# A gated delta-rule recurrence: loading keys and queries instead of the state, and the gates projected together

## The chip, the cores and the metric

The kernel runs on one core of a Trainium2 chip. A core has five engines that work side by side: TensorE (PE; PEld is its weight load), VectorE (DVE), ScalarE (ACT), GpSimd (POOL) and SyncE (SP), which here only issues transfers. The time is the device time of one execution in microseconds (us); the median of three runs counts.

## What is computed

The reference is a block of two parts: a recurrent mixer on x of 8 sequences x 512 steps x 256 channels, and two layers of local attention with a feed-forward part. The change touches the mixer's recurrence alone. Cut to that:

```python
q, k, v = (silu(causal_conv4(x @ W.T)) for W in (Wq, Wk, Wv))    # 8 heads, keys of 64, values of 128
a = sigmoid(x @ Wa.T + ba)                                       # one gate per value channel
beta = sigmoid(x @ Wb.T + bb)
for t in range(512):                                             # S: [batch, head, 64, 128]
    err = k[t] @ S - v[t]
    S = a[t] * S - beta[t] * outer(k[t], err)
    o[t] = q[t] @ S
# then: normalise o, multiply by sigmoid(x @ Wg.T), project
```

## The kernel before

`recurrence` goes through the 512 steps in 16 windows of 32 steps (WT); a window is two chunks of 16 steps (CT, `at.m` is 0 or 1), and a chunk is four blocks of four steps (ST). Of the 64 states (8 sequences x 8 heads) two heads share one tile: `S` is [128 = 2 heads x 64 keys, 32 pairs, 128 values]. Inside a chunk the steps of a block are solved one after the other on VectorE (`dve_sub`), blocks are coupled through TensorE (`pe_cross`), and the state is touched once per chunk. The next window's projections, convolutions and activations are woven into the same chunks.

Each engine has its program written out by hand in `pe_chunk`, `act_chunk`, `pool_chunk` and `dve_chunk`, and runs it strictly in that order; semaphores join them. In one chunk TensorE does:

- `pe_project` of a slot: of the 24 tiles of a window (8 gates `a`, 4 `q`, 4 `k`, 8 `v`, each two matmuls into bank `P_PS[i % 2]`), four go in each of six slots, three slots per chunk. ACT empties a tile: a gate by Sigmoid (line 610), the others by Identity into `conv`. A tile of kind RAW is also copied, and VectorE then convolves the copy; for kind CONV VectorE reads the bank itself, which is free only after that.
- `pe_gq`, `pe_turn_w` (eight transposes of W) and `pe_cross`, three times over; between them `pe_k_rows` (transposed keys), `pe_turn_decay` and `pe_gram` (32 small matmuls of keys and queries).
- `pe_spread` puts the decay of the chunk into the eight state banks `S_PS`, VectorE multiplies them by the state (`dve_fade`), `pe_update` adds the chunk's outer products, and ACT (banks 0 to 5) and VectorE (6, 7) copy the banks back to `S`.
- `pe_state_read(r, b4)`: keys and queries of the next chunk against the new state, 8 matmuls a call, 64 a chunk. The weight is the state and what moves is 32 columns of `KQ`:

```python
mm = pe.matmul(XS_PS[r][hh][:, (c % 16) * 32:(c % 16) * 32 + 32], S[rows, c, :],
               KQ[rows, nxt.par, :, c, nxt.t0:nxt.t0 + CT], start=True, stop=True)
```

The result stands in `XS_PS[r]` with the values in the partitions, as VectorE needs it in `dve_start` (line 869), which scales the reads of half r = 0, then r = 1. The next chunk's first slot of projections may start when half 0 is scaled (`xs_used`), because both use the banks `P_PS`.

ACT runs `act_silu` after each block's convolutions, so it goes from Sigmoid to Silu and back in each slot. GpSimd computes decays for the next chunk in `pool_decays` (lines 781 to 791): products, three `end` factors (784 to 786), running products; behind it stands `pool_decay_w(at, 3)` (line 774), for which `pe_turn_w(at, 3)` waits. beta * k is made in place in `KQ` (`pool_beta_k`) from rows that a transfer has put there.

Of the kernel before, what the change touches and what calls it, by code (L numbers as in the profile page):

```python
# [238 lines left out]
def recurrence(nc, wq, wk, wv, wa, ba, cw_qk, cb_qk, cw_v, cb_v, ident, row_mask, xn_d, beta_d, betak_d, o_d):  # L239
# [25 lines left out]
    with ExitStack() as ctx:  # L265
# [92 lines left out]
        with nc.Block() as block:  # L358
            @block.sync
            def _(sp):  # L360
# [23 lines left out]
            def _(pool):  # L384
# [6 lines left out]
                pool.memset(end[:, :, :, :, :], 1.0).then_inc(zeroed, 1)  # L391
                init((pool, prod_ready, 4), (pool, kb_ready, 1), (pool, v_ready, 1), (pool, cross_ready, 1),
                     (pool, dec_ready, 1), (pool, c_ready, 4), (pool, w_decayed, 3), (pool, v_added, 3))
# [12 lines left out]

            @block.tensor
            def _(pe):
                init((pe, proj_done, NT), (pe, gq_done, 4), (pe, turned_w, 8), (pe, x_done, 3), (pe, upd_done, 3),
                     (pe, xs_done, 2), (pe, spread_done, 3), (pe, gram_done, 1), (pe, kt_done, 2))  # L410
# [1727 lines left out]
```

## Time and profile before

| | us |
|---|---|
| median of 3 runs (4394.09 to 4396.65) | 4394.43 |
| the profiled execution | 4392.73 |
| its span in the trace | 4390.9 |
| PE, PEld busy | 3690.7, 2616.0 |
| DVE, ACT, POOL busy | 2446.1, 1940.7, 1734.9 |
| recurrence, about 100 to 2085: PE busy of 1985 | 1742.54 |

The profile gives for each group of instructions its line, count and mean duration, for each engine what it waited for, and the clock that TensorE was granted (1.00 is 2.4 GHz). In the recurrence this clock is 0.78 on the mean, in the two stages behind it 0.93 and 0.92. A matmul in single precision shows as two records of PE and two of PEld, a transpose as one of each; a record's duration overlaps that of its neighbours, so rates are read from start to start.

### The profile page before, as it was taken

How to read it: one execution, taken by the hardware profiler on the slowest of the kernel's cores; microseconds unless marked ns; L12 is line 12 of the kernel's file. 1: busy time of each engine (PE TensorE's matmuls, PEld its weight loads, DVE VectorE, ACT ScalarE, POOL GpSimd, SP SyncE). 2: the span in 40 equal slices, each digit the busy share in tenths (PEclk: the TensorE clock that was granted, in tenths of full speed). 3: DMA queues.
4: the chain of work that ended last, by engine and by line, in shares of the span. 5: the costliest groups of instructions: out<-in, count | busy, mean ns of one | idle time of the engine just before them, and what ended most of it. 6: DMA issues, size and time to landing. Idle time of an engine off the chain costs nothing. (4 is left out here: it accounts for less than half of the span.)

```text
span 4390.9 us, 71805 instructions
## 1 busy us (share of the span) xinstructions
PE 3690.7 (84%) x24772; PEld 2616.0 (60%) x24772; DVE 2446.1 (56%) x4626; ACT 1940.7 (44%) x3961; POOL 1734.9 (40%) x1911
## 2 busy tenths in 40 slices
PE   4888888888888888888899689798987797878887
PEld 2777777777777777777788354545453543435353
DVE  4566666666665666665555655545452636454362
ACT  4555555455555555554444343434341524334241
POOL 1556555565555565555122422323230504132140
PEclk8777877778877788777899889899998898988988
DMA  4001000000000000000322301010002000000000
GB/s 153 18 28 28 28 28 26 4 28 28 28 28 28 28 28 28 28 15 23 134 97 98 94 1 20 1 20 1 10 1 72 11 1 30 1 30 1 20 1 15
DMA packets 127494, 138.14 MB, mean 31 GB/s; under 512 B 76929, under 2 KB 106769, under 8 KB 120593
## 3 DMA queue, kind: packets, MB, share of 16 engines
q1 hardware_dynamic: 127120, 133.29, 10.0%
q8 instruction: 219, 3.59, 0.3%
q14 instruction: 155, 1.26, 0.1%
HBM read 92.10 MB, written 41.17 MB: 30 GB/s over the span
## 5 line engine op out<-in xcount | busy, mean ns | idle before, releaser
L1523 PE MATMUL f_mm<-f_wqkv,f_X 128*128 128x512 f32 x768 | 361.9, 617 | 95.0 <-ACT f_qk_all L1742 46.0
L1626 PE MATMUL f_mm<-f_cen,f_w 128*128 128x512 f32 x768 | 351.5, 618 | 30.8 <-ACT f_cen L1807 21.5
L1891 POOL TENSOR_TENSOR f_PR<-f_PR,f_rinv 128x1024 f32<-128x1024 f32 (+1 forms) x128 | 214.9, 1679 | 307.1 <-DVE f_rinv L1977 305.9
L858 DVE SCALAR_TENSOR_TENSOR r_conv<-r_p,r_cw,r_conv 128x256 f32<-128x256 f32 x612 | 286.1, 481 | 56.1 <-ACT r_conv L625 41.4
L1523 PEld LDWEIGHTS f_mm<-f_wqkv,f_X 128*128 128x128 f32 x768 | 142.4, 196 | 282.1 <-issue 186.6
L1626 PEld LDWEIGHTS f_mm<-f_cen,f_w 128*128 128x128 f32 x768 | 150.7, 198 | 234.7 <-issue 199.6
L1784 ACT ACTIVATE f_PR<-f_sim,f_nmax 128x256 f32<-128x256 f32 (+1 forms) x512 | 221.8, 445 | 145.3 <-DVE f_nmax L1959 128.4
L768 POOL TENSOR_TENSOR r_XO<-r_XO,r_V 128x256 f32<-128x256 f32 x96 | 66.8, 723 | 550.3 <-DVE r_XO L869 550.3
L1867 POOL TENSOR_TENSOR f_qk_all<-f_qk_all,f_sqr_rot 128x1024 f32<-128x1024 f32 x64 | 150.2, 2348 | 335.2 <-DVE f_sqr_rot L1933 335.2
L453 PE MATMUL r_t<-r_id,r_W 128*128 128x128 f32 x1024 | 156.4, 301 | 120.8 <-POOL r_W L774 79.3
L1882 POOL TENSOR_TENSOR f_X<-f_x_next,f_X 128x1024 f32<-128x1024 f32 x16 | 30.3, 1895 | 541.1 <-SPq L1684 309.1
L495 PEld LDWEIGHTS r_p<-r_KQ,r_S 64*128 64x128 f32 x2112 | 230.5, 327 | 15.0 <-issue 15.0
L495 PE MATMUL r_p<-r_KQ,r_S 64*128 64x32 f32 x2112 | 238.9, 398 | 0.0
L1959 DVE TENSOR_REDUCE f_nmax<-f_sim 128x4 f32<-128x1024 f32 (+1 forms) x128 | 139.6, 1091 | 167.0 <-PE f_sim L1553 158.9
L651 ACT ACTIVATE r_w_rows<-r_t 128x512 f32<-128x512 f32 x256 | 140.8, 596 | 206.1 <-PE r_t L453 204.4
L495 PE MATMUL r_g<-r_KQ,r_S 64*128 64x32 f32 x2112 | 231.6, 397 | 0.0
L495 PEld LDWEIGHTS r_g<-r_KQ,r_S 64*128 64x128 f32 x2112 | 229.3, 330 | 0.0
L2032 DVE SCALAR_TENSOR_TENSOR f_hid<-f_mm,f_b,f_gel 128x512 f32<-128x512 f32 x96 | 72.1, 751 | 270.4 <-PE f_mm L1626 240.6
L469 PE MATMUL r_x<-r_cross,r_w_rows 128*128 128x64 f32 x1536 | 191.1, 278 | 29.0 <-ACT r_w_rows L651 29.0
L453 PEld LDWEIGHTS r_t<-r_id,r_W 128*128 128x128 f32 x1024 | 122.1, 152 | 155.2 <-POOL r_W L774 113.4
L1840 ACT ACTIVATE f_gel<-f_mm,f_b 128x512 f32<-128x512 f32 x96 | 66.0, 687 | 329.4 <-PE f_mm L1626 329.3
L426 PE MATMUL r_p<-r_xn_w,r_wa 128*128 128x256 f32 x544 | 173.4, 459 | 44.4 <-PEq L358 25.6
(217 smaller groups left out, 9277.7 us busy)
## 6 DMA issues: line engine op xcount, KB each, us to landing
g_o_in<-o_d SPq DMA_DIRECT2D x18, 1024.0 KB, 5.9
r_bt<-beta_d SPq DMA_DIRECT2D x17, 1024.0 KB, 6.5
o_d<-r_V SPq DMA_DIRECT2D x16, 1024.0 KB, 4.5
r_KQ<-betak_d SPq DMA_DIRECT2D x34, 256.0 KB, 5.1
r_xn_w<-xn_d SPq DMA_DIRECT2D x18, 256.0 KB, 5.8
g_xn_in<-xn_d SPq DMA_DIRECT2D x18, 256.0 KB, 2.8
x_d<-g_x SPq DMA_DIRECT2D x17, 256.0 KB, 3.5
xf_d<-g_xf SPq DMA_DIRECT2D x17, 256.0 KB, 2.1
```

Of the source, the lines that this page charges most:

```text
L426: mm = pe.matmul(P_PS[i % 2][:, 0:B * (hi - lo)], w_sb[:, k, n * P:(n + 1) * P], xn_w[:, par, k, :, lo:hi], start=(k == 0), stop=(k == KC ...
L453: mm = pe.transpose(T_PS[half][:, i * P:(i + 1) * P], W[:, 4 * g:4 * g + 4, :, :].rearrange("p c h s -> p (c h s)"), id_sb[:, :])
L469: mm = pe.matmul(flat(j % 2).rearrange("p (k h n) -> p h k n", k=2, h=2)[:, :, :, g * 16:(g + 1) * 16], w_rows[:, g, :], cross[:, j - 1, : ...
L495: mm = pe.matmul(XS_PS[r][hh][:, (c % 16) * 32:(c % 16) * 32 + 32], S[rows, c, :], KQ[rows, nxt.par, :, c, nxt.t0:nxt.t0 + CT], start=True ...
L651: nc.scalar.activation(w_rows[:, 4 * half:4 * half + 4, :], T_PS[half][:, :].rearrange("p (g n) -> p g n", g=4), ACT.Copy)\
L858: ins = dve.scalar_tensor_tensor(out=conv[:, s, :, :], in0=src[:, :, tap:tap + WT], scalar=c_w[:, cc, tap:tap + 1], in1=conv[:, s, :, :], ...
L1523: m = pe.matmul(b.ps[:, :], X[:, u, k, off:off + P], w_qkv[:, k, kind * INNER:(kind + 1) * INNER], start=(k == 0), stop=(k == KC - 1))
L1626: m = pe.matmul(b.ps[:, :], w_1[:, k, col:col + P], cen[:, u, k, :], start=(k == 0), stop=(k == KC - 1))
L1784: nc.scalar.activation(PR[:, k % 4, h4, lo:], b.ps[:, hh, i, lo:], ACT.Exp, bias=nmax[:, k % 2, h4:h4 + 1], accum_out=rsum[:, k % 2, h4:h4 ...
L1867: own.order(pool.tensor_tensor(r, r, rot.rearrange("p (h d) -> p h d", d=D), ALU.add), s["rot_used"], n(it, TT, i + 1))
L1891: pool.tensor_tensor(pr, pr, ri, ALU.mult).then_inc(s["scaled"], 1)
L1959: own.order(dve.tensor_reduce(nmax[:, k % 2, :], b.ps[:, :, :, lo:].rearrange("p a b n -> p (a b) n"), AX.X, ALU.max, negate=True), s["max ...
```

## The change

The state read turns its operands round. `KQ` is laid out so that the 16 keys and 16 queries of a pair and chunk stand side by side; they are the weight (64 x 32), and the state moves (128 columns). Each result has 32 partitions, the column quarter `b4` of the array, and lands in the new `R_PS`. ACT (three banks) and VectorE (`dve_read`, one bank) copy the four result banks of a chunk to `reads`, which lies over unused `coef` entries, and `pe_turn_read` transposes them, eight transposes per half, into the banks where they were before. A lone transpose stands ahead of each half's reads.

The slots now hold 7, 3, 3, 7, 2 and 2 tiles, with four gates at the front of slots 0 and 3 and the bank named per tile. The block-diagonal copy of keys goes behind `act_out(0)`. The three `end` factors are computed in `pool_ends` at the end of the chunk, in one buffer instead of two. beta goes to a buffer of its own, `btk`. In the diff, "..." marks what is left out: declarations, the unpacking of the fourth entry of a tile, index changes of `KQ` in `pe_gram`, `act_silu` and `pool_products`, and the fill ahead of the loop.

```diff
-    SLOT = ((("a", 0, GATE), ("q", 0, RAW), ("k", 0, CONV), ("k", 1, CONV)),
-            (("a", 1, GATE), ("q", 1, RAW), ("k", 2, CONV), ("k", 3, CONV)),
-            (("a", 2, GATE), ("v", 0, RAW), ("q", 2, CONV), ("q", 3, CONV)),
-            (("a", 3, GATE), ("v", 5, RAW), ("v", 1, CONV), ("v", 2, CONV)),
-            (("a", 4, GATE), ("a", 5, GATE), ("v", 3, CONV), ("v", 4, CONV)),
-            (("a", 6, GATE), ("a", 7, GATE), ("v", 6, CONV), ("v", 7, CONV)))
+    SLOT = ((("a", 0, GATE, 0), ("a", 1, GATE, 1), ("a", 2, GATE, 0), ("a", 3, GATE, 1),
+             ("q", 0, RAW, 0), ("k", 0, CONV, 1), ("k", 1, CONV, 0)),
+            (("q", 1, RAW, 0), ("k", 2, CONV, 1), ("k", 3, CONV, 0)),
+            (("v", 0, RAW, 0), ("q", 2, CONV, 1), ("q", 3, CONV, 0)),
+            (("a", 4, GATE, 0), ("a", 5, GATE, 1), ("a", 6, GATE, 0), ("a", 7, GATE, 1),
+             ("v", 5, RAW, 0), ("v", 1, CONV, 1), ("v", 2, CONV, 0)),
+            (("v", 3, CONV, 0), ("v", 4, CONV, 1)),
+            (("v", 6, CONV, 0), ("v", 7, CONV, 1)))
...
-        KQ = sb("KQ", [P, 2, 2, NC_, WT])
+        KQ = sb("KQ", [P, 2, NC_, MCH, 2, CT])
+        btk = sb("btk", [P, NC_, WT])
...
+        reads = coef[:, 2:4, :, :, :].rearrange("p j n k x -> p (j n k x)")[:, 0:1024].rearrange("p (h n) -> p h n", h=2)
+        R_PS = ((G_PS[:, 0, :], G_PS[:, 1, :]), (T_PS[0][:, :], T_PS[1][:, :]))
...
-                if i >= 2 and TILES[i - 2][2] == CONV:
-                    pe.wait_ge(conv_done, at.w(NCONV, CONV_OF[i - 2] + 1))
+                same = [o for o in range(i) if TILES[o][3] == bank]
+                if not same:
+                    pe.wait_ge(conv_done, at.w(NCONV, NCONV, back=1))
+                elif TILES[same[-1]][2] == CONV:
+                    pe.wait_ge(conv_done, at.w(NCONV, CONV_OF[same[-1]] + 1))
                 else:
-                    pe.wait_ge(proj_used, at.w(NT, i - 1))
+                    pe.wait_ge(proj_used, at.w(NT, same[-1] + 1))
...
                 if j == 0 and half == 0:
-                    pe.wait_ge(s_act, at.n(6, 6, back=1))
+                    pe.wait_ge(read_act, at.n(3, 3, back=1))
                 elif j == 0:
-                    pe.wait_ge(s_dve, at.n(2, 1, back=1))
+                    pe.wait_ge(read_dve, at.n(1, 1, back=1))
...
-        def pe_state_read(pe, at, r, b4):
+        def pe_state_read(pe, at, r):
             nxt = at.next()
-            if b4 == 0 and r == 0:
+            if r == 0:
                 pe.wait_ge(kb_ready, nxt.w(1, 1))
                 pe.wait_ge(act_done, nxt.w(NCONV, Q_DONE))
-            if b4 == 0 and r == 1:
                 pe.wait_ge(c_copied, nxt.n(4, 2))
-            if b4 == 0:
-                pe.wait_ge(s_act, at.n(6, 2 * r + 2))
-            copied_s(pe, at, 4 * r + b4)
+                copied_s(pe, at, 3)
+            else:
+                pe.wait_ge(kt_copied, nxt.n(2, 2))
+                copied_s(pe, at, 5)
+                copied_s(pe, at, 7)
+            pe.transpose(R_PS[r][0][:, 0:P], id_sb[:, :], id_sb[:, :])
             for i in range(4):
-                c = 16 * r + 4 * i + b4
-                for hh in range(2):
-                    rows = slice(64 * hh, 64 * hh + 64)
-                    mm = pe.matmul(XS_PS[r][hh][:, (c % 16) * 32:(c % 16) * 32 + 32], S[rows, c, :],
-                                   KQ[rows, nxt.par, :, c, nxt.t0:nxt.t0 + CT], start=True, stop=True)
-            if b4 == 3:
-                mm.then_inc(xs_done, 1)
+                for b4 in range(4):
+                    c = 16 * r + 4 * i + b4
+                    for hh in range(2):
+                        rows = slice(64 * hh, 64 * hh + 64)
+                        mm = pe.matmul(R_PS[r][hh][32 * b4:32 * b4 + 32, i * P:(i + 1) * P],
+                                       KQ[rows, nxt.par, c, nxt.m, :, :].rearrange("p k t -> p (k t)"), S[rows, c, :],
+                                       start=True, stop=True)
+            mm.then_inc(read_done, 1)
+
+        def pe_turn_read(pe, at, r):
+            pe.wait_ge(read_act, at.n(3, r + 2))
+            if r == 1:
+                pe.wait_ge(read_dve, at.n(1, 1))
+            for hh in range(2):
+                for i in range(4):
+                    mm = pe.transpose(XS_PS[r][hh][:, i * P:(i + 1) * P], reads[:, hh, i * P:(i + 1) * P], id_sb[:, :])
+            mm.then_inc(xs_done, 1)
...
             pe_update(pe, at, (2, 3))
-            pe_state_read(pe, at, 0, 0)
-            pe_state_read(pe, at, 0, 1)
+            pe_state_read(pe, at, 0)
             pe_update(pe, at, (4, 5, 6, 7))
-            pe_state_read(pe, at, 0, 2)
-            pe_state_read(pe, at, 0, 3)
-            for b4 in range(4):
-                pe_state_read(pe, at, 1, b4)
+            pe_turn_read(pe, at, 0)
+            pe_state_read(pe, at, 1)
+            pe_turn_read(pe, at, 1)
...
+        def act_read(act, at, r):
+            act.wait_ge(read_done, at.n(2, r + 1))
+            act.wait_ge(xs_done, at.n(2, r + 2))
+            for hh in range(2 - r):
+                nc.scalar.activation(reads[:, hh, :], R_PS[r][hh], ACT.Copy).then_inc(read_act, 1)
...
-            act_block_diag(act, own, at)
             act_project(act, nwin, slot)
             act_coef(act, at, 2)
             act_w(act, at, 0)
             act_out(act, at, 0)
+            act_block_diag(act, own, at)
             act_silu(act, nwin, group)
             act_project(act, nwin, slot + 1)
...
-            for f in range(6):
+            for f in range(4):
                 act_state(act, at, f)
+            act_read(act, at, 0)
+            for f in (4, 5):
+                act_state(act, at, f)
+            act_read(act, at, 1)
             act_silu(act, nwin, group + 3)
...
-            own.later(pool.tensor_copy(e[:, :, :, 2], a[:, :, :, 3]))
-            own.later(pool.tensor_tensor(e[:, :, :, 1], a[:, :, :, 2], a[:, :, :, 3], ALU.mult))
-            own.later(pool.tensor_tensor(e[:, :, :, 0], a12[:, cp, :, :], a[:, :, :, 3], ALU.mult))
...
+        def pool_ends(pool, own, at):
+            pool.wait_ge(w_ready, at.n(4, 4, back=1))
+            a = Aw[:, at.par, :, :, at.t0:at.t0 + CT].rearrange("p h c (j t) -> p (h c) j t", t=ST)
+            own.later(pool.tensor_tensor(end[:, :, :, 1], a[:, :, :, 2], a[:, :, :, 3], ALU.mult))
+            own.later(pool.tensor_copy(end[:, :, :, 2], a[:, :, :, 3]))
+            pool.tensor_tensor(end[:, :, :, 0], a12[:, at.cp, :, :], a[:, :, :, 3], ALU.mult).then_inc(end_ready, 1)
...
-            kb = KQ[:, at.par, 0, :, :]
-            pool.tensor_tensor(kb, kb, Kw[:, at.par, :, :], ALU.mult).then_inc(kb_ready, 1)
+            halves = lambda x: x.rearrange("p c (m t) -> p c m t", m=MCH)
+            pool.tensor_tensor(KQ[:, at.par, :, :, 0, :], halves(btk[:, :, :]), halves(Kw[:, at.par, :, :]), ALU.mult)\
+                .then_inc(kb_ready, 1)
...
             pool_coef(pool, own, nxt, 1)
+            pool_ends(pool, own, nxt)
...
+            if j == 0:
+                dve.wait_ge(end_ready, at.n(1, 1))
...
+        def dve_read(dve, at):
+            dve.wait_ge(read_done, at.n(2, 2))
+            dve.wait_ge(xs_done, at.next().n(2, 1))
+            dve.tensor_copy(reads[:, 1, :], R_PS[1][1]).then_inc(read_dve, 1)
...
             for f in (6, 7):
                 dve_state(dve, at, f)
+            dve_read(dve, at)
             dve_conv(dve, own, nwin, group + 3, 1)
...
-                        sp.wait_ge(gq_done, At(it, wq_ * MCH).n(4, 1))
+                        sp.wait_ge(kb_ready, at.w(1, 1))
                         for hh in range(2):
-                            sp.dma_start(KQ[64 * hh:64 * hh + 64, 1 - wq_, 0, :, :].rearrange("p c t -> p (c t)"),
+                            sp.dma_start(btk[64 * hh:64 * hh + 64, :, :].rearrange("p c t -> p (c t)"),
```

On TensorE, at the end of an even chunk: before, the reads (L495) stand among the updates (L546); `r_p`, `r_g`, `r_t` and `r_x` are the PSUM banks.

```order
L546 MATMUL r_g<-r_w_rows,r_k_rows 128x128 x8
L489 REGISTER_ALU
L477 REGISTER_ALU
L495 MATMUL r_p<-r_KQ,r_S 128x32 x16
L546 MATMUL r_x<-r_w_rows,r_k_rows 128x128
L546 MATMUL r_t<-r_w_rows,r_k_rows 128x128 x2
```

The same place after, from the update of banks 2 and 3 (L567) on, with the waits of the read (L486) and the lone transpose (L501):

```order
L567 MATMUL r_g<-r_w_rows,r_k_rows 128x128 x8
L486 ISA
L501 MATMUL r_g<-r_id 128x128
L507 MATMUL r_g<-r_S,r_KQ 32x128 x32
L567 MATMUL r_x<-r_w_rows,r_k_rows 128x128
L567 MATMUL r_t<-r_w_rows,r_k_rows 128x128 x2
...
L567 MATMUL r_x<-r_w_rows,r_k_rows 128x128
L518 MATMUL r_p<-r_id,r_coef 128x128 x8
L486 REGISTER_ALU
L501 MATMUL r_t<-r_id 128x128
L507 MATMUL r_t<-r_S,r_KQ 32x128 x32
L518 MATMUL r_g<-r_id,r_coef 128x128 x8
```

All 32 reads of a half now stand together and wait for all four state banks of that half; the transposes of half 0 stand behind the second update, those of half 1 at the very end.

On VectorE, at the end of an even chunk, before: two state copies, then two convolutions, then the scaling of half 0.

```order
L918 COPY r_S<-r_t 128x4x128
L918 COPY r_S<-r_x 128x4x128
L852 REGISTER_ALU
L856 REGISTER_ALU
L858 SCALAR_TENSOR_TENSOR r_conv<-r_raw,r_cw,r_conv 128x256 x3
```

The same place after; L963 is the copy of a result bank in `dve_read`.

```order
L958 COPY r_S<-r_t 128x4x128
L958 COPY r_S<-r_x 128x4x128
L962 REGISTER_ALU
L963 COPY r_coef<-r_t 128x512
L890 REGISTER_ALU
L894 REGISTER_ALU
L896 SCALAR_TENSOR_TENSOR r_conv<-r_raw,r_cw,r_conv 128x256 x3
L890 REGISTER_ALU
L894 REGISTER_ALU
L896 SCALAR_TENSOR_TENSOR r_conv<-r_raw,r_cw,r_conv 128x256 x3
```

The two convolutions have moved behind a copy that waits for the last read of TensorE.

## Rows read from the trace of the kernel before

**Rows 1.** The line that starts each chunk's solves: count, shortest, median, longest ns, first and last start.

```profile
L885 DVE TENSOR_TENSOR r_x<-r_x,r_V x32: 432/433/433, 142.9 to 2019.0; 128x256 f32<-128x256 f32 x32
```

**Rows 2.** Waits of the recurrence: who waited for whom, us in total, times, longest.

```profile
DVE r_x L869 <- PE r_g L495: 151.3, 30, 5.3
PEld r_t L453 <- POOL r_W L774: 111.5, 31, 5.2
...
PEld r_p L426 <- ACT r_A L610: 79.6, 60, 1.6
```

**Rows 3.** VectorE in order of time: start, us, instruction, count, idle before and releaser.

```profile
991.60 0.50 DVE L869 TENSOR_TENSOR r_x<-r_g,r_dec_c 128x128 f32<-128x128 f32 x2 [5.32 <-PE r_g L495]
...
1039.82 0.68 DVE L918 COPY r_S<-r_x 128x512 f32<-128x512 f32 x1
1040.41 2.95 DVE L858 SCALAR_TENSOR_TENSOR r_conv<-r_raw,r_cw,r_conv 128x256 f32<-128x256 f32 x6
...
1049.57 0.50 DVE L869 TENSOR_TENSOR r_x<-r_g,r_dec_c 128x128 f32<-128x128 f32 x2 [4.80 <-PE r_g L495]
...
1059.58 0.62 DVE L892 TENSOR_TENSOR r_x<-r_x,r_dec 128x384 f32<-128x384 f32 x1 [1.68 <-PE r_x L469]
...
1067.28 2.68 DVE L858 SCALAR_TENSOR_TENSOR r_conv<-r_raw,r_cw,r_conv 128x256 f32<-128x256 f32 x3
1069.98 0.62 DVE L892 TENSOR_TENSOR r_x<-r_x,r_dec 128x384 f32<-128x384 f32 x1
...
1080.16 0.57 DVE L892 TENSOR_TENSOR r_x<-r_x,r_dec 128x384 f32<-128x384 f32 x1 [2.39 <-PE r_x L469]
...
1111.60 0.50 DVE L869 TENSOR_TENSOR r_x<-r_g,r_dec_c 128x128 f32<-128x128 f32 x2 [5.31 <-PE r_g L495]
```

**Rows 4.** TensorE in order of time, at the end of an even chunk.

```profile
1033.50 3.62 PE L495 MATMUL r_p<-r_KQ,r_S 64*128 64x32 f32 x32
1037.05 0.57 PE L546 MATMUL r_x<-r_w_rows,r_k_rows 32*128 32x128 f32 x1
...
1039.07 3.63 PE L495 MATMUL r_p<-r_KQ,r_S 64*128 64x32 f32 x32
1042.51 7.02 PE L495 MATMUL r_g<-r_KQ,r_S 64*128 64x32 f32 x64
```

**Rows 5.** Stretches: length, busy us of each engine, PEclk, DMA share, GB/s.

```profile
1028.40:1033.50 5.10, 5.10 (x57) 4.88 (x57) 2.66 (x6) 1.86 (x4) 5.10 (x7) 0.51 0.01 3
...
1042.50:1049.40 6.90, 6.90 (x66) 6.89 (x66) 2.23 (x6) 2.85 (x4) 0.00 (x0) 0.50 0.01 2
```

**Rows 6.** TensorE in order of time: forms and idle stretches elsewhere in the window.

```profile
1001.43 1.08 PE L426 MATMUL r_p<-r_xn_w,r_wa 128*128 128x256 f32 x4
...
1017.89 0.76 PE L529 MATMUL r_x<-r_KQ,r_bd_k 128*32 128x32 f32 x64
...
1027.09 1.06 PE L453 MATMUL r_t<-r_id,r_W 128*128 128x128 f32 x8 [1.78 <-DVE r_W L902]
...
1055.17 0.92 PE L434 MATMUL r_g<-r_prod,r_ones 64*128 64x384 f32 x4
...
1057.57 1.97 PE L469 MATMUL r_x<-r_cross,r_w_rows 128*128 128x64 f32 x16 [0.46 <-ACT r_w_rows L651]
...
1088.45 1.97 PE L453 MATMUL r_t<-r_id,r_W 128*128 128x128 f32 x8 [4.95 <-POOL r_W L774]
```

**Rows 7.** ACT in order of time: state copies, and a table load.

```profile
1033.62 1.08 ACT L670 ACTIVATE r_S<-r_g 128x512 f32<-128x512 f32 x2 [2.08 <-PE r_g L546]
...
1058.28 1.28 ACT L646 ACT_TABLE_LOAD   x1
```

**Rows 8.** GpSimd in order of time, in the odd chunk: end factors, decay of W.

```profile
1081.19 0.67 POOL L784 COPY r_end<-r_A 128x256 f32<-128x256 f32 x1
...
1082.46 0.84 POOL L786 TENSOR_TENSOR r_end<-r_a,r_A 128x256 f32<-128x256 f32 x1
...
1086.81 1.59 POOL L774 TENSOR_TENSOR r_W<-r_W,r_dec 128x768 f32<-128x768 f32 x1
```

More of the change, by code:

```diff
@@ L294, in recurrence @@
         a12 = sb("a12", [P, 2, N_, NSUB])
-        end = sb("end", [P, 2, N_, NSUB, ST])
+        end = sb("end", [P, N_, NSUB, ST])
         S = sb("S", [P, NC_, DV])
@@ L323, in recurrence @@
                              "c_copied", "o_copied", "s_act", "halo_done"))
-        dt_copied = sem("dt_copied")
+        end_ready, dt_copied, read_done, read_act, read_dve = (sem(n) for n in ("end_ready", "dt_copied", "read_done", "read_act", "read_dve"))
         prod_ready, kb_ready, v_ready, cross_ready, dec_ready, c_ready, w_decayed, v_added = (sem(n) for n in (
@@ L390, in _ @@
                 pool.memset(dec_e[:, :, :, :], 0.0)
[L391 removed]
+                pool.memset(end[:, :, :, :], 1.0).then_inc(zeroed, 1)
                 init((pool, prod_ready, 4), (pool, kb_ready, 1), (pool, v_ready, 1), (pool, cross_ready, 1),
[L393 removed]
+                     (pool, dec_ready, 1), (pool, end_ready, 1), (pool, c_ready, 4), (pool, w_decayed, 3), (pool, v_added, 3))
             @block.vector
@@ L409, in _ @@
                 init((pe, proj_done, NT), (pe, gq_done, 4), (pe, turned_w, 8), (pe, x_done, 3), (pe, upd_done, 3),
-                     (pe, xs_done, 2), (pe, spread_done, 3), (pe, gram_done, 1), (pe, kt_done, 2))
+                     (pe, xs_done, 2),  (pe, spread_done, 3), (pe, gram_done, 1), (pe, kt_done, 2))
         def pe_project(pe, at, slot):
             par = at.par
-            for i in range(4 * slot, 4 * slot + 4):
-                kind, n, mode = TILES[i]
+            for i in range(SLOT_AT[slot], SLOT_AT[slot + 1]):
+                kind, n, mode, bank = TILES[i]
                 w_sb = {"q": w_q, "k": w_k, "v": w_v, "a": w_a}[kind]
@@ L603, in act_project @@
             par = at.par
-            for i in range(4 * slot, 4 * slot + 4):
-                kind, n, mode = TILES[i]
+            for i in range(SLOT_AT[slot], SLOT_AT[slot + 1]):
+                kind, n, mode, bank = TILES[i]
                 act.wait_ge(proj_done, at.w(NT, i + 1))
-                ps = P_PS[i % 2]
+                ps = P_PS[bank]
                 if mode == GATE:
@@ L628, in conv_column @@
         def conv_column(i):
-            kind, n, mode = TILES[i]
+            kind, n, mode, bank = TILES[i]
             return {"q": 0, "k": HP, "v": 2 * HP}[kind] + n
@@ L635, in act_silu @@
                 i = TILE_OF[ci]
-                kind, n, mode = TILES[i]
+                kind, n, mode, bank = TILES[i]
                 act.wait_ge(conv_done, at.w(NCONV, ci + 1))
@@ L980, in _ @@
                 for r in range(2):
-                    for b4 in range(4):
-                        pe_state_read(pe, BEFORE, r, b4)
+                    pe_state_read(pe, BEFORE, r)
+                    pe_turn_read(pe, BEFORE, r)
                 with pe.Fori(0, NW // 2) as it:
@@ L1039, in _ @@
                     dve_conv(dve, own, FILL, group)
+                dve_read(dve, BEFORE)
                 own.restart()
```

29 lines of the change are left out of this document (18 added, 11 removed).

## Prediction

> **What bounds the kernel now.** I read the waits of the recurrence stage first, then the start times of its chunks, then the engines in order of time for one window (two chunks), and last the granted clock. The change touches only the recurrence: 32 chunks of 60.5 us, (2019.0-142.9)/31 in [rows 1]. In the list of waits the reader is to see three long ones, each once per chunk or window: VectorE waiting for TensorE's state reads (151.3 us), TensorE waiting for GpSimd's decay of W (111.5 us), TensorE waiting for the gates' sigmoid (79.6 us) [rows 2]. TensorE is the spine: each chunk is project, turn W, cross, three times over, then spread, update and state read, and VectorE's solves lie between them.
>
> I call the first chunk of a window even, the second odd, and T the start of VectorE's scaling of the second half of the reads. T is 991.60, 1049.57 (odd) and 1111.60 [rows 3]; 1049.57-991.60 = 58.0 and 1111.60-1049.57 = 62.0 (about 2 us of that is the loop's branch, once in four chunks).
>
> **End of a chunk (term 1).** Let U be the end of update (2, 3), 1033.5, where the reads start. Before, U is followed by 16 reads (3.6 us), update (4..7) (2.0), 16 reads (3.6), 32 reads (7.0) [rows 4], so T is U + 16.07, and only PE works in it. A read costs 7.02/32 = 0.22 us and takes two records; the weight is 64x128, the moving side 32 columns, and the granted clock is 0.50 throughout (1.2 GHz) [rows 5]. The Trainium skill, TensorE: Matmul & The Clock Gate, section "LDWEIGHTS (loading the stationary operand)", has the load cost go with the columns of the weight, not its rows; by it 128 columns at 1.2 GHz would be an estimated 107 ns, and the rows' 7.02/64 = 110 ns per record agree. That is what the swap would remove.
>
> After, a read loads 32 columns and moves 128, in 8 array tiles (2 row halves x 4 column quarters), 4 reads in each tile per half of the state. The trace has no such form. Nearest row: update (4..7), 128 moving columns, 4 matmuls in each of 4 tiles, 2.0 us at clock 0.50 [rows 4, 5]. Four column tiles do run side by side: the gram block is 32 matmuls (64 records) in 0.76 us [rows 6]. I take X = 2.0 us for 32 reads. Bounds: 1.0 (the same at full clock) and 4.0 (row halves one after the other); the far end is 7.0 (nothing gained). Added: two lone transposes (0.25 each) and 16 transposes of results (1.97 per 8 cold, 1.06 warm [rows 6]), three ACT copies (1.08 for two [rows 7]) and one DVE copy (0.68 [rows 3]), all of them waited for.
> The new order after U, even and odd alike: ACT copies states 2 and 3, PE waits, 1.3; lone transpose and read 0, 2.3 (U+3.6); update (4..7) 2.0 (U+5.6; the copies of read 0 lie under it); 8 transposes 2.0 (U+7.6; the copies of states 4 to 7 lie under them); read 1, 2.3 (U+9.9); copies of read 1, 0.8 (U+10.7); 8 transposes 2.0 (U+12.8).
> - Odd chunk: T at U+12.85 instead of 16.07: -3.2. VectorE scales the first half meanwhile (1.5).
> - Even chunk: two convolutions (2.95) stand behind dve_read on VectorE's queue. Before they lay under the reads [rows 3]. Now: U+10.7 + 2.95 + 1.5 for scaling the first half = U+15.15: -0.9 only. TensorE's first projection waits for that too.
>
> **Seven tiles in the first slot (term 2).** The three gates put first cost 3 x 0.92 = 2.8 us of TensorE (a tile is four records; 1.08 less the drain) [rows 6] between T and cross 1. Before, the second solve starts at T+10.0 (1059.58) with VectorE idle in front of it, so it moves to T+12.85 in both chunks.
>
> **What comes back (term 3).** Slots 2 and 3 lose a gate each in the even chunk, two in the odd one, and four of six table loads per chunk (1.28 each [rows 7]); the wait for the sigmoid goes.
> - Even: turn_w 3 starts at T+35.5 (1027.09 [rows 6]); with 4.9 for the last solve, worked out below, a stage is (35.5-4.9)/3 = 10.2, bound by TensorE. Stage 1 loses a tile (0.9) and the sigmoid wait (79.6/60 = 1.3 [rows 2]), but ACT's block-diagonal copy and the one table load left (1.28) now stand ahead of its projection work, and TensorE waits for that: -0.6 in all. Stage 2 goes down to what solve, turn, copy and cross take by themselves, 8.4 (below): -1.8. With +2.8 the fourth solve and turn_w 3 start 0.4 late.
> - Odd: stage 1 is bound by VectorE: from 1059.58 the solve and three convolutions run to 1069.96, the next solve starts at 1069.98, no idle time; 10.4 less 2.95 and 2.68 for the convolutions leaves 4.8 for a solve, 4.9 with its handover [rows 3]. Stage 1 stays 10.4. Stage 2 was 10.2; now solve 4.9, turn 1.1, first copy 0.46, cross 1.97: 8.4 [rows 6]. The fourth solve starts at T+31.7 (12.85+10.4+8.4; before T+30.6, 1080.16), W is ready at T+36.6. Before, turn_w 3 started at T+38.9 after 4.95 us idle, because of GpSimd [rows 6]. GpSimd loses three "end" instructions here, 0.67+0.67+0.84 = 2.2 [rows 8] (the middle one stands in no row and is taken as the first); its decay of W, done at T+38.8 (1086.81+1.59), is then ready by T+36.6, or sooner, as the window's last tile comes earlier. They come back behind pool_coef at the chunk's end, and the first solve of the next chunk waits for them (end_ready); behind them on GpSimd's queue stand only the products for gq 2, and both have the whole of U to T for it, so I put them at nothing; uncovered they would cost 2.2. So turn_w 3 at T+36.7: -2.2, and with 1.5 us idle instead of 4.95 it runs warm, -0.7 up to U.
>
> **The clock in the odd chunk (term 4).** After the gram block TensorE has nothing until W of the third solve: idle from about T+25.0 to T+28.3, then transposes. The trace has 4.95 us idle, after which the clock is at 0.50, and 1.78 us idle plus 1.06 us of transposes, after which the updates run at 0.51 [rows 5, 6]. 3.3 us plus transposes lies between and stands in no row. If the clock falls here, turn, cross, gq and spread run at half speed and turn_w 3 ends 3.7 us later; I give it one in two: +1.85 per window.
> The Trainium skill, same page, section "Part 4: PE-mode transpose", says that transposes do not count as work for the clock. By that rule the stretch without other matmuls is 4.9 us, as long as the one after which the clock fell; the even chunk's fall with transposes in it agrees. The sum would be rival 2's.
>
> **Sum.** Even: +0.4 - 0.9 = -0.5. Odd: -2.2 - 0.7 - 3.2 + 1.85 = -4.25. A window: -4.75 us; 16 windows: -76 us. The profiled execution took 4392.73 us (span 4390.9): 4392.7 - 76 = 4316.7; the median of the runs is 1.7 above it: 4318 us. Everything else costs nothing: the strided writes and reads of KQ have the same element counts and GpSimd and ACT wait there; btk's transfer is the same 256 KB, issued after kb_ready, a chunk before use.
>
> **Rivals.**
> 1. *The clock rises during the reads.* Read 0 and update (4..7) now fill the array for 4.3 us, and the projections that bring it back to 1.00 are dense too. Against: 5.1 us of spread and update ran at 0.51 [rows 5]. If it rises, X is 1.0, update 1.0, turns 1.1 and the projections lose their cold start: up to 12 us per window more, half of it if it rises midway: 4318 - 95 = 4223.
> 2. *The clock always falls in the odd chunk*: +1.85 more, 16 x -2.9: 4348. *Never*: 16 x -6.6: 4289.
> 3. *Slower.* The two row halves of a read don't overlap, since both write the same 32 PSUM partitions: X = 4.0, four times 2.0 per window on the path (dve_read waits for both): -4.75 + 8 = +3.25, 4318 + 128 = 4446. It decides from X = 3.2 us on (4.75/4 above 2.0). For it: the reads of before got little from their two halves (0.22 us each, two halves). Against: the ones block's two halves overlap and write the same partitions too (4 records of 384 columns in 0.92 us, where 4 of 256 columns without halves took 1.08 [rows 6]).
> 4. *No change.* The early gates are not won back, because the added copies and waits between engines each take some 0.3 us more than I put; eight new handovers of a chunk then eat 2.4 us of it, 4.75 per window: 4394. The Trainium skill, TensorEngine Tiling (Array Packing), section "PSUM Bottleneck", warns that copies out of PSUM become the bound once tiling makes the matmuls quick; this trace has the copies hidden, so it can't show that.
>
> **How the numbers follow.** Forecast with either clock in the odd chunk (4289 to 4348): 0.56. Rival 1: 0.14. Rival 3: 0.12. Rival 4: 0.08, half of it within 0.2%. The other 0.10 lies between forecast and rival 4, mostly faster. The range 4235 to 4402 leaves out half of rival 1 and most of rival 3. 0.2% is 9 us, about what a measurement of this kernel tells from no change: faster 0.79, same 0.06, slower 0.15.
>
> **What would show it.** T minus U: 12.9 in odd and 15.2 in even chunks. 32 reads in about 2.0 us; 4.0 is rival 3. The second solve at T+12.9. Two table loads per chunk. TensorE's wait for GpSimd's W gone from the odd chunk, turn_w 3 near T+36.7. A clock of 1.00 between U and T is rival 1; a fall near T+28 in the odd chunk is term 4. I am wrong if the chunk's mean isn't about 58.1 us.

## The result, and the profile after

The changed kernel takes 4277.39 us (median of four runs, 4270.92 to 4278.26), the kernel before 4395.54 in the same session: a ratio of 0.9727, 95% interval [0.971, 0.9744]. Forecast were 4318 and a range of 4235 to 4402. Ratios leave out a run over 1.5% above the fastest of its kernel, which concerns one run of one experiment. The profiled execution has a span of 4275.9 us, 115 less than before.

All of it is in the recurrence. The line that starts a chunk's solves gives (1904.3-141.1)/31 = 56.9 us a chunk, where [rows 1] gave 60.5:

```profile
L923 DVE TENSOR_TENSOR r_x<-r_x,r_V x32: 431/433/433, 141.1 to 1904.3; 128x256 f32<-128x256 f32 x32
```

The start times of the same few lines in 31 chunks give the table below (means; T as in the prediction, U the end of update (2, 3); stage 1 goes from the second solve to the third, stage 2 from there to the fourth; turn_w 3 is the last turning of W; every fourth chunk, an odd one, ends with the loop's branch).

| us | even, before / after | odd, before / after | odd with branch, before / after |
|---|---|---|---|
| second solve, from T | 11.1 / 12.4 | 10.2 / 13.6 | 10.1 / 14.0 |
| stage 1 | 10.5 / 9.6 | 10.4 / 9.5 | 10.4 / 9.5 |
| stage 2 | 9.9 / 8.6 | 10.2 / 10.3 | 10.2 / 10.2 |
| turn_w 3, from T | 36.6 / 35.6 | 39.1 / 39.5 | 38.9 / 39.8 |
| U, from T | 43.0 / 42.0 | 46.3 / 46.4 | 46.0 / 46.9 |
| from U to the next T | 16.0 / 13.5 | 16.0 / 10.3 | 16.0 / 13.3 |
| chunk | 59.0 / 55.5 | 62.3 / 56.7 | 62.1 / 60.2 |

16 x 3.5 + 8 x 5.6 + 8 x 1.9 = 116 us: the whole difference, within rounding. Of it 16 x 2.5 + 8 x 5.7 + 8 x 2.7 = 107 us lie between U and T. What TensorE does there, at the end of an even chunk, answers to [rows 4] (start, us, instruction, count, idle before and releaser):

```profile
976.83 0.47 PE L501 MATMUL r_g<-r_id 128*128 128x128 f32 x1 [1.19 <-ACT r_S L692]
977.23 1.96 PE L507 MATMUL r_g<-r_S,r_KQ 64*32 64x128 f32 x64
...
981.14 1.25 PE L518 MATMUL r_p<-r_id,r_coef 128*128 128x128 f32 x8
982.71 0.30 PE L501 MATMUL r_t<-r_id 128*128 128x128 f32 x1 [0.32 <-DVE r_S L958]
982.94 1.16 PE L507 MATMUL r_t<-r_S,r_KQ 64*32 64x128 f32 x64
984.99 1.06 PE L518 MATMUL r_g<-r_id,r_coef 128*128 128x128 f32 x8 [0.90 <-DVE r_coef L963]
989.17 6.67 PE L435 MATMUL r_p<-r_xn_w,r_wa 128*128 128x256 f32 x16 [3.11 <-DVE r_XO L907]
```

32 reads take 1.96 us; X was 2.0. But the second 32 take 1.16, and the transposes behind them 1.06: the clock has risen. The stretches of the same chunk say so (length, busy us of the engines, PEclk, DMA share, GB/s), and that it is gone again when the projections begin:

```profile
979.20:981.10 1.90, 1.90 (x32) 1.71 (x32) 0.00 (x0) 1.08 (x2) 1.24 (x3) 0.50 0.03 9
981.60:986.00 4.40, 3.19 (x81) 2.44 (x79) 2.74 (x6) 1.66 (x4) 0.00 (x0) 1.00 0.00 0
986.10:989.10 3.00, 0.00 (x0) 0.00 (x0) 2.93 (x9) 1.75 (x3) 0.00 (x0) 0.87 0.00 0
989.20:994.50 5.30, 5.30 (x13) 4.22 (x14) 4.92 (x12) 1.21 (x3) 0.00 (x0) 0.50 0.00 0
1015.70:1019.20 3.50, 1.06 (x8) 0.86 (x8) 3.29 (x9) 1.09 (x4) 3.27 (x4) 0.98 0.02 5
1019.30:1023.00 3.70, 3.68 (x18) 3.58 (x18) 1.17 (x3) 1.39 (x4) 3.39 (x5) 0.50 0.01 2
```

The last two are in stage 2 of the odd chunk: TensorE idle and transposing, then cross 3 at half clock. On VectorE (answering to [rows 3]) the reader sees the two convolutions behind the copy of the last read, T at 989.03, the three later solves of the odd chunk, and the loop's branch (DVEq) that now stands bare ahead of a chunk:

```profile
984.15 0.69 DVE L963 COPY r_coef<-r_t 128x512 f32<-128x512 f32 x1 [1.59 <-PE r_t L507]
984.76 2.95 DVE L896 SCALAR_TENSOR_TENSOR r_conv<-r_raw,r_cw,r_conv 128x256 f32<-128x256 f32 x6
...
989.03 0.49 DVE L907 TENSOR_TENSOR r_x<-r_g,r_dec_c 128x128 f32<-128x128 f32 x2
...
1003.28 0.61 DVE L930 TENSOR_TENSOR r_x<-r_x,r_dec 128x384 f32<-128x384 f32 x1 [1.97 <-PE r_x L478]
...
1010.99 1.83 DVE L896 SCALAR_TENSOR_TENSOR r_conv<-r_raw,r_cw,r_conv 128x256 f32<-128x256 f32 x3
1012.75 0.60 DVE L930 TENSOR_TENSOR r_x<-r_x,r_dec 128x384 f32<-128x384 f32 x1
...
1023.00 0.57 DVE L930 TENSOR_TENSOR r_x<-r_x,r_dec 128x384 f32<-128x384 f32 x1 [2.47 <-PE r_x L478]
...
1048.24 0.50 DVE L907 TENSOR_TENSOR r_x<-r_p,r_dec_c 128x128 f32<-128x128 f32 x2 [2.69 <-DVEq L1091]
```

In the kernel before, VectorE's branch lay under the reads, and the branch that stood bare was TensorE's, ahead of the first projection of the chunk that follows:

```profile
1113.49 2.07 PE L426 MATMUL r_p<-r_xn_w,r_wa 128*128 128x256 f32 x4 [1.94 <-issue]
```

So the even chunks are of two kinds: the second solve comes at T+12.1 behind the branch and at T+10.0 elsewhere before, at T+13.2 and T+11.5 after.

Of the three waits of [rows 2] VectorE's for the reads and TensorE's for GpSimd's W are gone from the head of the list, and TensorE's for the sigmoid (60 times before) stands once. What is there instead waits for VectorE and for copies:

```profile
DVE r_conv L896 <- ACT r_conv L644: 81.4, 30, 4.2
ACT r_coef L698 <- PE r_g L507: 77.2, 31, 2.5
PE r_p L435 <- DVE r_XO L907: 76.0, 30, 3.5
...
PEld r_p L435 <- DVE r_XO L907: 52.7, 15, 3.7
...
PEld r_g L501 <- ACT r_S L692: 45.8, 31, 1.5
```

### The profile page after: what moved, and what is told of

Read it like the earlier page. It is cut to its first block and busy times, and to the rows that moved or that the text cites. A ratio compares the mean times of both kernels' runs of the same rounds, so it can differ in the third digit from the quotient of the medians.

```text
span 4275.9 us, 73030 instructions
## 1 busy us (share of the span) xinstructions
PE 3492.1 (82%) x25366; PEld 2374.8 (56%) x25366; DVE 2473.9 (58%) x4659; ACT 1814.8 (42%) x3924; POOL 1733.6 (41%) x1911
## 3 DMA queue, kind: packets, MB, share of 16 engines
q1 hardware_dynamic: 127120, 133.29, 10.2%
## 5 line engine op out<-in xcount | busy, mean ns | idle before, releaser
L435 PE MATMUL r_p<-r_xn_w,r_wa 128*128 128x256 f32 x544 | 183.1, 509 | 112.7 <-DVE r_XO L907 80.1
L478 PE MATMUL r_x<-r_cross,r_w_rows 128*128 128x64 f32 x1536 | 217.2, 301 | 28.0 <-ACT r_w_rows L673 28.0
L478 PEld LDWEIGHTS r_x<-r_cross,r_w_rows 128*128 128x128 f32 x1536 | 203.9, 214 | 50.6 <-ACT r_w_rows L673 36.5
L435 PEld LDWEIGHTS r_p<-r_xn_w,r_wa 128*128 128x128 f32 x544 | 139.4, 265 | 151.7 <-issue 57.4
L938 DVE TENSOR_TENSOR r_tmp<-r_coef,r_x 128x384 f32<-128x384 f32 (+2 forms) x384 | 192.4, 501 | 24.6
L780 POOL TENSOR_TENSOR r_prod<-r_KQ,r_K 128x192 f32<-128x192 f32 (+2 forms) x390 | 196.7, 540 | 8.9 <-issue 8.7
```

Source lines behind the costliest of these rows:

```text
L435: mm = pe.matmul(P_PS[bank][:, 0:B * (hi - lo)], w_sb[:, k, n * P:(n + 1) * P], xn_w[:, par, k, :, lo:hi], start=(k == 0), stop=(k == KC - 1))
L478: mm = pe.matmul(flat(j % 2).rearrange("p (k h n) -> p h k n", k=2, h=2)[:, :, :, g * 16:(g + 1) * 16], w_rows[:, g, :], cross[:, j - 1, : ...
L780: ins = pool.tensor_tensor(pr[:, :, :, PAIR[i]], KQ[:, par, :, at.m, :, j * ST + i + 1:(j + 1) * ST].rearrange("p c k t -> p k c t"), Kw[: ...
L938: own.run(dve.tensor_tensor(tmp[:, :, :, 0:n], c, w, ALU.mult))
```

## The experiments

Two theories stood after the result. A: the turned reads and the clock that rises in them give the gain, the grouped gates give little. B: the grouped gates give about half. Ratios are to the kernel before, run in the same session.

**The parts of the change.** First the changed kernel on the old slots:

```diff
-    SLOT = ((("a", 0, GATE, 0), ("a", 1, GATE, 1), ("a", 2, GATE, 0), ("a", 3, GATE, 1),
-             ("q", 0, RAW, 0), ("k", 0, CONV, 1), ("k", 1, CONV, 0)),
+    SLOT = ((("a", 0, GATE, 0), ("q", 0, RAW, 1), ("k", 0, CONV, 0), ("k", 1, CONV, 1)),
...
```

> The changed kernel with the old slots (four tiles each, gates spread over all six); reads, copies, result transposes, the later block-diagonal copy and the later end factors stay. Theory A (the turned reads, with the clock that rises in them, give the gain; the grouped gates give little): 4265 to 4290 us, the end of a chunk as in the changed kernel (10.3 to 13.4 us from update (2, 3) on), second solve at T+10, no idle stretch of TensorE in stage 2 of the odd chunk. Theory B (the grouped gates, through fewer table loads and waits for the sigmoid, give about half): 4330 us or more.

Measured: 4312.48 us, 0.9828 [0.9812, 0.9845], between the two. The ends of the chunks were as in the changed kernel; stage 1 had grown from 10.4 to 11.5 us, and to 13.0 in the even chunks behind the branch. The cause stands in TensorE's timeline of this run:

```profile
1078.41 1.11 PE L433 MATMUL r_p<-r_xn_w,r_wq 128*128 128x280 f32 x4
1081.44 3.09 PE L433 MATMUL r_p<-r_xn_w,r_wk 128*128 128x280 f32 x8 [1.92 <-ACT r_A L627]
```

ACT's block-diagonal copy (1.28 us), moved by the change, and both table loads stand ahead of the sigmoid there. So this was no clean half of the change. The same with the copy at the head again:

```diff
                 act_halo(act, nwin)
+            act_block_diag(act, own, at)
             act_project(act, nwin, slot)
...
-            act_block_diag(act, own, at)
             act_silu(act, nwin, group)
```

> The run with the old slots again, and now the block-diagonal copy of keys back at the head of ACT's chunk as well: what is left of the change is the turned reads and the later end factors. Theory A (in the run before, the later copy and two table loads stood together ahead of the sigmoid, and TensorE waited up to 1.9 us for it): stage 1 goes back from 11.5 to 10.4 us, the time falls by 20 to 40 us to about 0.973 to 0.978 of the kernel before, so the turned reads alone give as much as the whole change. Theory B (the grouped gates are worth 1% by themselves): stays at 0.983.

Measured: 4249.06 us, 0.9678 [0.9652, 0.9704], faster than the whole change and than A expected. With the turned reads in place, theory B fails: the grouped gates, with the moved copy, cost about 0.5% on top of them. Then the new slots alone:

```diff
-    SLOT = ((("a", 0, GATE), ("q", 0, RAW), ("k", 0, CONV), ("k", 1, CONV)),
+    SLOT = ((("a", 0, GATE, 0), ("a", 1, GATE, 1), ("a", 2, GATE, 0), ("a", 3, GATE, 1),
+             ("q", 0, RAW, 0), ("k", 0, CONV, 1), ("k", 1, CONV, 0)),
...
```

> The kernel before with the new slots alone (four gates at the front of slots 0 and 3); reads as before. Theory A: between -0.6% and +0.5%, 4370 to 4415 us: the second solve of a chunk 2.8 us later, about 2.3 us won back in the even chunk, and in the odd chunk a fall of TensorE's clock in stage 2 that eats what is won. Theory B: 4340 us or less.

Measured: 4411.83 us, 1.0042 [1.0026, 1.0057], as A has it. All of the change but the turned reads (new slots, later block-diagonal copy, `pool_ends`):

```diff
-            act_block_diag(act, own, at)
             act_project(act, nwin, slot)
...
             pool_coef(pool, own, nxt, 1)
+            pool_ends(pool, own, nxt)
```

> The whole change without the turned reads: new slots, later block-diagonal copy, later end factors; reads as before. Theory A: 0.997 to 1.004 of the kernel before; GpSimd's W no longer holds TensorE in the odd chunk, but TensorE's clock falls in its stage 2. Theory B: 0.99 or less.

Measured: 4338.73 us, 0.9843 [0.9789, 0.9898], in B's range and not in A's (the median of all four runs gives 0.988). Its four runs lie 88 us apart (4294 to 4382), where seven of the kernel before lay within 15, and the profile is of the slowest, so no stage is timed by it. The times go with the clock: the mean granted over the whole run was 0.837 at 4382 us and 0.856 at 4294. In the profile two of 31 chunks have the old reads at full clock (9.8 us from U to T, 16.0 in the others), so the turned reads are not the only order in which the clock can be up there; what decides it from run to run isn't shown. What of it is the later end factors:

```diff
             pool_coef(pool, own, nxt, 1)
+            pool_ends(pool, own, nxt)
...
+            if j == 0:
+                dve.wait_ge(end_ready, at.n(1, 1))
```

> The kernel before with the later end factors alone: GpSimd's decay of W is 2.2 us earlier in each odd chunk, where TensorE waits 4.95 us for it. Expected: turn_w 3 of the odd chunk from T+39 to T+37, 1.5 to 2.2 us less a window, 4355 to 4368 us (0.992 to 0.995), and so the turned reads alone are worth about 2.5% in the run with old slots. If something else holds TensorE there: 0.999 to 1.001.

Measured: 4365.44 us, 0.9941 [0.9925, 0.9958], turn_w 3 of the odd chunk at T+37.1. So the end factors give 0.6%. The turned reads on top of them give 2.6% on the old slots (0.9941 to 0.9678), but only about 1.2% on the new ones (0.9843 to 0.9727). The gates with the moved copy give about 1% without the turned reads (0.9941 to 0.9843) and take 0.5% beside them. Both steps that use 0.9843 have its wide interval. Neither theory holds whole: A does on the old slots, and without the turned reads the gates are worth something, as B has it.

**The clock at the end of a chunk.** Dense matmuls whose result is not used go ahead of the last transposes of W, where TensorE waits for the last solve. In the changed kernel:

```diff
+        def pe_fill(pe, at, n):
+            pe.wait_ge(w_copied, at.n(8, 6))
+            for i in range(n):
+                pe.matmul(T_PS[i % 2][:, 0:512], id_sb[:, :], w_a[:, 0, 0:512], start=True, stop=True)
...
+            pe_fill(pe, at, 2)
             pe_turn_w(pe, at, 3)
```

> The changed kernel with two dense matmuls (128x128, 512 columns, result not used) ahead of the last transposes of W, where TensorE waits for the last solve. If idle time there is what lowers the clock before the updates, they run at 1.00 and the time falls by 2 to 4 us a chunk, to 4150 to 4215 us. If the clock falls because spread and update fill too little of the array, it falls anyway, and the matmuls cost 0 to 0.5 us a chunk: 4277 to 4295.

Measured: 4208.6 us, 0.9587 [0.957, 0.9603]. In the even chunk turn_w 3 to U went from 6.4 to 4.3 us: the clock holds through spread and update if TensorE was busy ahead of them. In the odd chunk it had already fallen in stage 2, the filling itself ran at half clock, and turn_w 3 came 3.5 us later (2.8 in chunks with the branch). But it was back up behind the filling, so U came only 0.9 and 0.1 us later, and U to T took 8.7 instead of 10.3. The same edit in the kernel before:

```diff
             pe_spread(pe, at, (2, 3))
+            pe_fill(pe, at, 2)
             pe_turn_w(pe, at, 3)
```

> The kernel before with the two dense matmuls ahead of the last transposes of W, nothing else. It tells whether the reads of before were slow by their form or by the clock. Theory A (by both: the loads of 128 columns leave the array half empty, so the clock falls in them whatever stands ahead): the updates run at 1.00 at first, the 64 reads fall back to 0.50 after some us; 4340 to 4390 us. Theory C (idle time ahead of the updates was the whole cause, and with it gone the old reads run at full clock in 7 us): 4390 less 32 x 6, 4200 us or less.

Measured: 4300.32 us, 0.979 [0.9774, 0.9807], between A and C. In even chunks the clock held through spread and update, in every second one through all 64 reads:

```profile
988.75 1.98 PE L495 MATMUL r_p<-r_KQ,r_S 64*128 64x32 f32 x32
...
991.76 1.98 PE L495 MATMUL r_p<-r_KQ,r_S 64*128 64x32 f32 x32
993.56 3.84 PE L495 MATMUL r_g<-r_KQ,r_S 64*128 64x32 f32 x64
998.16 2.07 PE L426 MATMUL r_p<-r_xn_w,r_wa 128*128 128x256 f32 x4 [0.76 <-DVE r_XO L876]
```

In the other even chunks it fell about 2 us into the reads, with TensorE busy without a gap since the update began, so idle time isn't the only thing that lets it fall:

```profile
1104.18 1.98 PE L495 MATMUL r_p<-r_KQ,r_S 64*128 64x32 f32 x32
...
1107.96 3.62 PE L495 MATMUL r_p<-r_KQ,r_S 64*128 64x32 f32 x32
1111.40 7.02 PE L495 MATMUL r_g<-r_KQ,r_S 64*128 64x32 f32 x64
```

At full clock U to T is 9.1 us with the old reads. With the turned reads at full clock it is 8.7 (odd chunks of the run below with everything together): the 64 reads take 2.3 us instead of 7.8, but copies, waits and transposes take nearly all of it back. So at full clock the turn of operands is worth 0.4 us from U to T. At half clock throughout the turned reads would take 12.9: an estimate from the next run, odd chunks, 15.6 less its two waits of 2.75. That is 3.1 less than 16.0. In odd chunks of this run, where TensorE waits 3 us for GpSimd after the filling, all stayed at 0.50 and 16.0 us.

**What lifts the clock in the reads.** Transposes of half 0 ahead of the second update:

```diff
-            pe_update(pe, at, (4, 5, 6, 7))
             pe_turn_read(pe, at, 0)
+            pe_update(pe, at, (4, 5, 6, 7))
```

> The changed kernel with the eight transposes of half 0 ahead of update (4..7), so that read 0 and the update no longer stand together. Theory A (reads and update back to back are what lifts the clock, transposes do not count): the clock rises later or not before the next chunk's projections, read 1 mostly at half clock (1.96 us), time up by 1 to 3 us a chunk, 4300 to 4370 us. Theory D (any busy TensorE lifts it): the clock rises as before, time up only by the wait for the copies of read 0, 0.5 to 1 us a chunk, 4290 to 4310.

Measured: 4407.52 us in one run, above both. TensorE's timeline:

```profile
1036.45 1.96 PE L507 MATMUL r_g<-r_S,r_KQ 64*32 64x128 f32 x64
...
1039.66 1.97 PE L518 MATMUL r_p<-r_id,r_coef 128*128 128x128 f32 x8 [1.25 <-ACT r_coef L698]
...
1045.15 0.45 PE L501 MATMUL r_t<-r_id 128*128 128x128 f32 x1 [1.50 <-DVE r_S L958]
1045.53 1.96 PE L507 MATMUL r_t<-r_S,r_KQ 64*32 64x128 f32 x64
1048.44 1.94 PE L518 MATMUL r_g<-r_id,r_coef 128*128 128x128 f32 x8 [0.95 <-DVE r_coef L963]
```

Two bare waits, for the copies of read 0 and of the states, take 1.25 + 1.50 = 2.75 us a chunk, where the changed kernel has about 0.2 at the second place: 2.5 more, or 80 of the 130 us lost. I had priced one of them. The other 50 us go with the clock: the median record of read 1 lasts 417 ns here and 269 in the changed kernel, and the mean clock of the recurrence is 0.75 against 0.81. With the same work in this order the rise came late or not at all, as A says. That it is the matmuls standing together, and not the idle time added, this run can't separate.

**The clock in the odd chunk (term 4).** The last tile of the window is projected three times over:

```diff
-                for k in range(KC):
+                for k in list(range(KC)) * (3 if i == NT - 1 else 1):
```

> The changed kernel with the two matmuls of a window's last tile (v7) issued three times over, same result: 2 us more work for TensorE in the idle stretch of the odd chunk's stage 2. If the idle stretch is what lowers the clock there, it stays at 1.00 up to the fourth solve, the stage goes from 10.3 to 8.5 us, cross 3 from 3.6 to 2.0, and the time falls by 16 x 2 to 3.7 us, to 4215 to 4245. If the clock falls for another reason: 4275 to 4300.

Measured: 4241.49 us, 0.9666 [0.9649, 0.9682]. Stage 2 of the odd chunk is 8.6 us, 8.4 by the prediction for the case that the clock holds; cross 3 is back at 2.00:

```profile
1114.90 3.99 PE L435 MATMUL r_p<-r_xn_w,r_wv 128*128 128x280 f32 x16
...
1122.56 2.00 PE L478 MATMUL r_x<-r_cross,r_w_rows 128*128 128x64 f32 x16 [0.25 <-ACT r_w_rows L673]
```

**VectorE's queue in the even chunk.**

```diff
-            dve_conv(dve, own, nwin, group + 3, 0, 1)
+            dve_conv(dve, own, nwin, group + 3, 0, 2)
             for f in (6, 7):
                 dve_state(dve, at, f)
+            dve_conv(dve, own, nwin, group + 3, 2)
             dve_read(dve, at)
-            dve_conv(dve, own, nwin, group + 3, 1)
```

> The changed kernel with the even chunk's convolutions taken ahead of VectorE's copy of the last read (two ahead of the state copies, one behind them). If VectorE's queue is what sets the start of the odd chunk (transposes of half 1 end at 986.0, scaling of half 1 starts at 989.0), T comes 2 to 3 us earlier in each even chunk: 4230 to 4245 us, 0.965. If TensorE's cold start behind it sets it, nothing: 4275.

Measured: 4192.53 us, 0.9549 [0.9531, 0.9567], twice the gain expected.

```profile
1172.07 1.06 PE L518 MATMUL r_g<-r_id,r_coef 128*128 128x128 f32 x8 [0.89 <-DVE r_coef L963]
1173.31 3.72 PE L435 MATMUL r_p<-r_xn_w,r_wa 128*128 128x256 f32 x16 [0.17 <-DVE r_XO L907]
```

TensorE's idle time ahead of the projections is 0.17 us instead of 3.11, and the four gates take 3.72 instead of 6.67: the clock that rose in the reads now reaches the projections. Earlier T gives 2.4 us a window, the warm start 2.5 (second solve of the odd chunk at T+11.3).

**Together.** The early convolutions and both fillings:

```diff
-                for k in range(KC):
+                for k in list(range(KC)) * (3 if i == NT - 1 else 1):
...
+            pe_fill(pe, at, 2)
             pe_turn_w(pe, at, 3)
...
-            dve_conv(dve, own, nwin, group + 3, 0, 1)
+            dve_conv(dve, own, nwin, group + 3, 0, 2)
...
+            dve_conv(dve, own, nwin, group + 3, 2)
             dve_read(dve, at)
-            dve_conv(dve, own, nwin, group + 3, 1)
```

> The changed kernel with the early convolutions, the filling matmuls in stage 2 of the odd chunk and those ahead of the last transposes of W together. If the clock hangs on idle time alone, it stays at 1.00 through the end of every chunk: reads 1.16 us per 32, 49 to 52 us a chunk, 4040 to 4130 us. If spread and update by themselves let it fall: 4150 to 4180, the sum of the three single gains.

Measured: 4122.35 us, 0.9386 [0.9364, 0.9408]; mean clock of the recurrence 0.94, a chunk 52.3 us. The clock did not stay at 1.00: it still fell between U and T in most even chunks, and for 7 us in many odd ones from T+18 on. The three gains by themselves (1.4, 0.6 and 1.8%) would give 0.935, so together they lose a little. One loss is plain: TensorE is quicker now, and in the even chunk the two convolutions that now stand ahead of VectorE's state copies hold up the second half of the reads.

```profile
703.49 4.91 DVE L903 SCALAR_TENSOR_TENSOR r_conv<-r_raw,r_cw,r_conv 128x256 f32<-128x256 f32 x6
...
709.75 0.30 PE L501 MATMUL r_t<-r_id 128*128 128x128 f32 x1 [2.41 <-DVE r_S L965]
```

U to T is 12.5 us in the even chunks and 8.9 in the odd ones without the branch. One convolution ahead and the rest behind the state copies was not run. And the best guess for a better version: the same without the repeated projections, on the old slots and with the block-diagonal copy at the head:

```diff
-    SLOT = ((("a", 0, GATE, 0), ("a", 1, GATE, 1), ("a", 2, GATE, 0), ("a", 3, GATE, 1),
-             ("q", 0, RAW, 0), ("k", 0, CONV, 1), ("k", 1, CONV, 0)),
+    SLOT = ((("a", 0, GATE, 0), ("q", 0, RAW, 1), ("k", 0, CONV, 0), ("k", 1, CONV, 1)),
...
-                for k in list(range(KC)) * (3 if i == NT - 1 else 1):
+                for k in range(KC):
...
+            act_block_diag(act, own, at)
             act_project(act, nwin, slot)
...
-            act_block_diag(act, own, at)
             act_silu(act, nwin, group)
```

> Old slots, block-diagonal copy at the head of ACT's chunk, early convolutions, dense matmuls ahead of the last transposes of W, and the turned reads. The run with all of it on the new slots took 0.939, and with old slots instead of new the changed kernel went from 0.973 to 0.968. If the two add up: 0.932 to 0.938, 4090 to 4120 us. If the new slots' long first stretch is what keeps the clock up once TensorE starts warm: 0.945 or more.

Measured: 4124.35 us, 0.9391 [0.9369, 0.9413], the same, and just outside the 0.932 to 0.938 expected: old slots without the repeated projections do as well as new slots with them. Both beat the changed kernel by 3.5% (0.9386/0.9727 = 0.965).

## Why the prediction was right, and where it was wrong

The direction and the place were right, the cause in part, the size 42 us short of 118. The band for the forecast's own mechanism, 4289 to 4348, misses 4277; the range holds it because it reached towards rival 1. Between U and T I had 16 x (0.9 + 3.2) = 66 us, and 107 came. Step by step:

- *Cost of a turned read*: right. X 2.0, measured 1.96 at half clock; 1.0 against 1.16 at full clock. Rival 3 is out: eight tiles work side by side.
- *Term 1, odd chunk*: predicted U+12.85, measured 10.3, and 13.3 where the loop's branch comes. The step that failed is the one that kept the clock at 0.50 from U to T. It rose between U and T in nearly every chunk. I had this as rival 1 with 0.14 and "half of it if it rises midway", 95 us; it rose midway, and the whole result is 41 us beyond the forecast. "5.1 us of spread and update ran at 0.51" was the wrong row to judge by. The branch was not in the sum: VectorE now waits 2.69 us for its own. I had also read it wrongly: the 62.0 us of the odd chunk hold no branch (odd chunks without one take 62.3), TensorE's stood in the even chunk behind.
- *Term 1, even chunk*: predicted U+15.15, measured 13.5. That VectorE's convolutions set T is shown by moving them; what they cost besides, the warm start of the projections, I had not seen.
- *Term 2*: predicted +2.85 in both. Measured +1.3, +3.4 and +3.9: half of the even chunks begin at full clock, after the odd one's reads (second solve at T+11.5), and odd ones cold, after 3.1 us of idle time. It was a term of the clock as much as of three tiles.
- *Term 3*: even stages 0.9 and 1.3 shorter (predicted 0.6 and 1.8). Odd stage 1 I held at 10.4 as bound by VectorE, which it still is, but it is 9.5: the convolution from the copied tile takes 1.83 us here and took 2.68 in [rows 3] (where GpSimd stands idle the same three instructions take half of the 2.95 for two). Table loads came down to two a chunk and the wait for the sigmoid went, as predicted. The 1.3 us for that wait was too much: it is the mean for the weight load, and the matmuls themselves stood idle 0.8 to 1.1.
- *Term 4*: given as one in two, it came in all odd chunks but one (cross 3 3.64 us, stage 2 10.3), and the filled run shows that the idle stretch was its cause. Priced at 3.7 us a window, of which the sum took half, it is worth 2.2 by that run (36 us / 16). GpSimd's W no longer held turn_w 3, as predicted, and the end factors measured by themselves are worth 26 to 27 us.

The misses add up to 3.5 - 0.5 = 3.0 us in the even chunk. In the odd ones they cancel, 5.6 and 1.9 us won against 4.25 predicted, since term 2, term 4 and the branch take back what the reads gave; that this sum came so close was luck.

## What to carry to other kernels

If TensorE's clock stands at half in the stretch that a change touches, price every variant at both levels, and ask what the order of the work does to the clock in the stretches behind it: here the same work in another order took 3% (some three fifths of it new waits; one run), moving two convolutions (six instructions) on VectorE gave 1.8%, and useless matmuls 1.4%. Here the form that loads few columns and moves many was worth about 3.1 of 16 us at half clock and 0.4 of 9 at full clock. And measure the parts of a change in pairs: the turned reads were worth 2.6% on the old slots and about 1.2% on the new ones, and the grouped gates with the moved copy gave about 1% without the turned reads and took 0.5% beside them.

## What the runs showed of the hardware

Eight tiles of 64x32 with 128 columns moving ran side by side, 32 matmuls in 1.16 us at clock 1.00 and 1.96 at 0.50, though two of them write the same 32 partitions in different banks. A 64x128 weight with 32 columns moving costs 3.84/32 = 0.12 us at full clock and 0.22 at half. Dense matmuls ahead of spread and update kept the clock up for 5.6 to 14 us from the turning of W on; 3 us of idle time undid it, and in the kernel before it also fell in the reads with TensorE busy all the time. The wait for the copies behind a read (0.9 us) and ahead of it (1.19 us) is short and still as long as the 32 reads themselves.
